# One instruction of 1024 columns or two of 512 for the low part of a convolution tile

## The diff under test

GpSimd's `mov_lo` of a convolution tile is made by one instruction over all 1024 columns. It waits for both halves of `mov_hi` and signals once, so TensorE waits once for the tile, ahead of its first half, and the other waits for `mov_lo` count one signal a tile in place of two. VectorE's `mov_lo` and GpSimd's `sta_lo` stay as they are.

```diff
-        def wait_low(eng, s, h=1):
+        def wait_low(eng, s):
             if lo_on_dve(s):
                 eng.wait_ge(lo_dve, lows(s, True) + 1)
             else:
-                eng.wait_ge(lo_pool, 2 * lows(s, False) + h + 1)
+                eng.wait_ge(lo_pool, lows(s, False) + 1)
...
                 for h in range(2):
-                    wait_low(pe, s, h)
+                    if h == 0:
+                        wait_low(pe, s)
                     part = slice(h * HALF, (h + 1) * HALF)
...
-                for h, _, cols in HALVES:
-                    pool.wait_ge(hi_done, 2 * s + h + 1)
-                    nc.gpsimd.tensor_tensor(mov_lo[:, s % RING_LO, cols], ew[:, c % RING_EW, cols],
-                                            mov_hi[:, s % RING_HI, cols].bitcast(F32), ALU.subtract)\
-                        .then_inc(lo_pool, 1)
+                pool.wait_ge(hi_done, 2 * s + 2)
+                nc.gpsimd.tensor_tensor(mov_lo[:, s % RING_LO, :], ew[:, c % RING_EW, :],
+                                        mov_hi[:, s % RING_HI, :].bitcast(F32), ALU.subtract).then_inc(lo_pool, 1)
```

## What the kernel has to compute

```python
def _adapt_conv(h, edge_weight, W, b, is_last):
    h = h @ W + b
    norm = jnp.linalg.norm(h, axis=-1, keepdims=True)
    nh = h / jnp.maximum(norm, EPS)
    cos = jnp.einsum('bij,bkj->bik', nh, nh)
    ew = edge_weight * cos                         # 1024 x 1024 for each graph
    h = jnp.einsum('bpq,bqc->bpc', ew, h)
    if not is_last:
        h = jax.nn.relu(h)
    return h
```

## The kernel as it stood

| | before |
|---|---|
| device time, median of 3 runs | 820.14 us (815.98 to 823.96) |
| profiled execution | 811.21 us, span 809.4 us |
| TensorE matmul busy | 752.9 us, 93% of the span |
| VectorE busy | 564.1 us, 70% |
| ScalarE busy | 509.6 us, 63% |
| GpSimd busy | 578.3 us, 71% |
| chain that ended last | PE 68%, DVE 13%, ACT 10%, issue 5%, POOL 3% |

### Profiler output for the unedited kernel

The page is one execution under the profiler, slowest core; times in us unless marked ns, Lnnn a source line. Parts: engine busy times, 40 slices in busy tenths (PEclk is TensorE's granted clock), DMA queues, the critical chain, the costliest instruction groups (busy, mean ns, idle before and its releaser), DMA issues.

```text
span 809.4 us, 11770 instructions
## 1 busy us (share of the span) xinstructions
PE 752.9 (93%) x3712; PEld 618.0 (76%) x3712; DVE 564.1 (70%) x1284; ACT 509.6 (63%) x1273; POOL 578.3 (71%) x452
## 2 busy tenths in 40 slices
PE   4958779999899999999999999999989999999997
PEld 3746668887678788888687788888777878888885
DVE  5746556778878666586968775676887966666663
ACT  6743546576785666577767554667678556565562
POOL 1206378893846888897474979988383888889986
PEclk9978999999999999999999999999999999999999
DMA  9980300004453360001643542000454320000001
GB/s 342 326 325 1 130 1 1 1 2 155 161 178 104 104 235 1 1 0 57 210 150 107 181 139 95 1 1 1 159 206 131 108 101 27 0 1 2 1 1 52
DMA packets 34254, 76.91 MB, mean 95 GB/s; under 512 B 1296, under 2 KB 17680, under 8 KB 34192
## 3 DMA queue, kind: packets, MB, share of 16 engines
q1 hardware_dynamic: 34192, 76.16, 27.2%
HBM read 71.96 MB, written 4.19 MB: 94 GB/s over the span
## 4 chain that ended last, share of the span: by engine, by line
PE 68%; DVE 13%; ACT 10%; issue 5%; POOL 3%; DMA 1%; POOLq 0%; ACTq 0%; DVEq 0%
PE gram L370 24%; PE ysum L392 21%; PE ysum L401 11%; PE stage L417 8%; PE stage L419 4%; DVE ew L475 3%; POOL mov_lo L760 2%; ACT mov_hi L638 2%; ACT squares L722 2%; ACT val L656 2%; DVE stage L553 2%; ACT h_sb L656 1%; DVE bn L492 1%; DVE mov_lo L484 1%; DVE pair L508 1%
## 5 line engine op out<-in xcount | busy, mean ns | idle before, releaser
L760 POOL TENSOR_TENSOR mov_lo<-ew,mov_hi 128x512 fp32r<-128x512 f32 x384 | 489.4, 1310 | 175.4 <-ACT mov_hi L638 155.4
L475 DVE SCALAR_TENSOR_TENSOR ew<-gram,rnorm,adjt_sb 128x512 f32<-128x512 f32 x384 | 268.2, 743 | 128.6 <-PE gram L370 110.4
L638 ACT ACTIVATE mov_hi<-ew 128x512 fp32r<-128x512 f32 x384 | 224.7, 629 | 177.2 <-DVE ew L475 117.0
L392 PE MATMUL ysum<-mov_hi,sta_hi 128*128 128x512 f32 x512 | 174.1, 411 | 11.8 <-POOL sta_lo L772 6.5
L392 PE MATMUL ysum<-mov_hi,sta_lo 128*128 128x512 f32 x512 | 164.4, 392 | 0.0
L401 PE MATMUL ysum<-mov_lo,sta_hi 128*128 128x512 f32 x512 | 159.0, 393 | 2.0 <-DVE mov_lo L484 1.3
L370 PE MATMUL gram<-ht_lo,ht_hi 128*128 128x512 f32 x384 | 126.7, 391 | 0.0
L370 PE MATMUL gram<-ht_hi,ht_lo 128*128 128x512 f32 x384 | 123.5, 393 | 1.8 <-DVE ew L475 1.7
L370 PE MATMUL gram<-ht_hi 128*128 128x512 f32 x384 | 122.8, 391 | 0.0
L392 PEld LDWEIGHTS ysum<-mov_hi,sta_hi 128*128 128x128 f32 x512 | 91.1, 190 | 36.7 <-issue 23.9
L401 PEld LDWEIGHTS ysum<-mov_lo,sta_hi 128*128 128x128 f32 x512 | 95.5, 188 | 28.4 <-POOL mov_lo L760 4.5
(11 more groups left out here) (43 smaller groups left out, 623.4 us busy)
## 6 DMA issues: line engine op xcount, KB each, us to landing
adj_sb<-in_adj SPq DMA_DIRECT2D x32, 1024.0 KB, 5.3
adjt_sb<-in_adj_t SPq DMA_DIRECT2D x32, 1024.0 KB, 4.9
x_sb<-in_x SPq DMA_DIRECT2D x8, 512.0 KB, 6.2
out<-x_sb SPq DMA_DIRECT2D x8, 512.0 KB, 3.2
cst<-in_consts SPq DMA_DIRECT2D x1, 640.0 KB, 5.1
```

What stands on the lines that cost most here:

```text
L392: mm = nc.tensor.matmul(ysum[:, part], sta[:, q * P:(q + 1) * P], mov_hi[:, s % RING_HI, part], start=(q == 0 and sta is hi), stop=False)
L475: nc.vector.scalar_tensor_tensor(out=ew[:, c % RING_EW, cols], in0=gram[:, c % 2, cols], scalar=rnorm[plan.cos_index[f, g] % 4][:, q:q + 1 ...
L638: nc.scalar.activation(mov_hi[:, s % RING_HI, cols], ew[:, c % RING_EW, cols], ACT.Copy)\
L760: nc.gpsimd.tensor_tensor(mov_lo[:, s % RING_LO, cols], ew[:, c % RING_EW, cols], mov_hi[:, s % RING_HI, cols].bitcast(F32), ALU.subtract)\
```

## Expected

TensorE was taken to bound most of the convolutions, with GpSimd tight at phase ends. About 0.64 - 0.15 = 0.5 us a phase over 16 phases gave 820.1 + 8 = 828 us, taken as 827.5, range 820 to 833.

## On the chip

New time over old: 1.0508, so slower.

The changed kernel takes 860.91 us (median of 4 runs, 855.81 to 863.81) against 818.06 us (814.85 to 823.96) for the kernel before: a ratio of 1.0508, 95% interval 1.0425 to 1.0592. It is about 43 us slower. The profiled execution took 863.81 us, with a span of 862.0 us. The kernel before scatters more than the edited ones: 19 runs of it beside the first four experiments took 809.7 to 823.5 us with a median of 819.4, or 818.2 without the two that count as slow, so a difference from it is uncertain by several us.

A forecast was written before the change was run, and what follows sets the result against it.

The forecast's parts named there:

- Through most of the convolutions TensorE bounds the kernel.: In the convolutions, matmuls fill nearly all of each 24.7 us phase of eight tiles; GpSimd works 22.6 us of it.
- There is no slack left for a later GpSimd: At a phase's end, TensorE's second product starts at 732.66 us just as GpSimd's second half arrives, about 732.75.
- the estimate of 16 phases x 0.5 us = 8 us: Phase ends: 13 in GpSimd's record and some three before a sum of adj, each losing 0.5 us net.
- The gross cost: At a phase's end, GpSimd starting later and handing over the whole tile loses about 0.64 us a phase.
- The saving: On GpSimd, one instruction's fixed cost per tile comes back: 0.05 to 0.1 us, two tiles before the tight spot.
- The strongest way to the other side: On GpSimd, 1024 columns at once saving 0.3 us or more wins back the late start, last phase 2.5 us shorter: 817 us.

The follow-up runs named there:

- the first four experiments: Changed kernel with one-input `pair` (819.19 us), with one-input `pair` and `nbias` (816.12); kernel before with both (803.77); changed kernel with GpSimd's tile in two short instructions (843.65).

## Afterwards

### Why the prediction was wrong

**Main cause of the measured outcome.** One instruction of 1024 columns on GpSimd runs for 2.4 us where a half ran for 1.3 us, and two small VectorE instructions that read two SBUF tensors each (`pair` in every norm, `nbias` in every layer norm) do not get done while it runs. In the kernel after, 32 of the 40 `pair` started beside a running GpSimd instruction, and all 32 ended 0.02 to 0.03 us after it; the other 8 took 167 to 169 ns. `pair` went from 517 ns to 1535 ns in the mean, 40.7 us over its 40 instances, and it stands in front of `rnorm`, the next `ew`, and TensorE's next `gram` buffer. With `pair` alone made by an instruction of one input, the changed kernel took 819.2 us in place of 860.9: as much came back as the whole loss, part of it a blocking that the kernel before has too. Of the 41.5 us between the two kernels (860.9 and 819.4), 29.2 are the growth of the blocking (with `pair` and `nbias` both at one SBUF input the changed kernel took 44.8 us less, the kernel before 15.6 us less), and 12.3 are the late handover of `mov_lo`, net of GpSimd's cheaper work. It is the length that makes the blocking grow: with the late start and two short instructions in place of the long one it cost 16.8 us. The 12.3 us is firm; the scatter of the kernel before leaves 23 to 36 us for the growth. I had predicted 827.5 us, 820 to 833; the kernel took 860.9.

This agrees with the Trainium skill, "SBUF — State Buffer", section "Who interferes with whom": a VectorE instruction with two SBUF inputs contends with a GpSimd instruction that reads SBUF. The same page of the Trainium skill, section "SBUF: two separate sides", says that whichever of the two starts first holds the shared ports for its whole instruction. The trace bears it out: `pair` ended within 0.03 us of GpSimd's instruction in the phase end at 775 us, while `rec`, with one SBUF input, stayed at 200 ns, and `ew`, which takes one of its two tensors from PSUM, at 742 ns.

**"Through most of the convolutions TensorE bounds the kernel."** Right for the kernel before: its steady phases of 24.7 us are filled with matmuls. But the chain that makes the next phase's norms runs beside it with less slack than I supposed, and I did not look at it. The kernel before already lost 15.6 us through it (5 to 19).

**"There is no slack left for a later GpSimd", and the estimate of 16 phases x 0.5 us = 8 us.** That TensorE would wait for a later `mov_lo` at the end of a phase was right: with `pair` and `nbias` at one SBUF input, and so without the blocking, the changed kernel has such waits in 14 places, 6.5 us in all, and the kernel before in 4 places, 1.6 us in all. The net size of 12.3 us is one and a half times the estimate, and both of its terms were mis-sized. The gross cost was put at 10 us (16 x 0.64; the rows give 0.57 us of later start and 0.09 us between the tile's readiness and TensorE's start, which is 0.66). Measured it is 23 us: that is what a late start and a single handover cost when GpSimd still worked in two short instructions and `pair` and `nbias` had one SBUF input. The saving is larger as well: a tile costs 2.37 us in a row (five in 11.84 us) against 2.51, so 0.14 us a tile in place of 0.05 to 0.1, and going from those two short instructions to the single long one gave back 826.9 - 816.1 = 10.8 us. TensorE's waits for `mov_lo` explain about half of the 23 us (13.6 us against 1.6 us); where the rest arises was not followed.

**The step that failed.** The sum took 820.1 us and added 8 us for the engines that wait for `mov_lo`, and nothing else. It took VectorE's instructions to be independent of how GpSimd's work is cut, and so left out the growth of 29 us. The kernel before had shown it: three VectorE instructions on 128 x 8 elements of nearly the same kind took 517 ns and 425 ns in the mean with two SBUF inputs, and 201 ns with one, and 31 of its 40 `pair`, the one at 725.96 us among them (0.57 us), ended with a GpSimd instruction. That excess is bounded by the length of GpSimd's instruction, which the change took from 1.3 to 2.4 us.

**"The strongest way to the other side", 817 us by a saving of 0.3 us a tile.** The saving was 0.14 us, and even with the blocking away it did not outweigh the late start: the changed kernel was still 12.3 us the slower one.

**A part I did not foresee.** TensorE's clock. The stretch of 43 us around the entry of the next graph had a granted clock of 0.96, where the same work had 1.00 before. In it, just after TensorE had idled 1.59 us and 0.39 us, the clock was at the lower level, 0.50, and two matmuls took 1.20 us in place of 0.71. Over the whole span the granted clock was 0.967 to 0.974 in the runs of the changed kernel, 0.978 to 0.986 in those of the kernel before, and 0.984 to 0.986 in the changed kernel with `pair` and `nbias` at one input. An estimate from the profiled executions, as if TensorE bounded all of the span: the clock withheld 862.0 x 0.033 = 28 us after and 809.4 x 0.014 = 11 us before, so it is at most 17 of the 53 us between these two. Whether the idle time brings the lower clock on was not tested by itself.

### What to carry to other kernels

Before GpSimd's instructions are made longer (or shorter), list VectorE's instructions that read two SBUF tensors and that lie on a dependent chain, the tiny ones above all: each can be held for as long as one GpSimd instruction lasts. Here GpSimd's total fell by 30.7 us while the kernel lost 43 us, so the length counted and not the total. The sign in a profile is a small VectorE instruction whose mean is far above that of its neighbours of the same size and which ends together with a GpSimd one. Giving it one SBUF input (or taking the other from PSUM) is worth a try by itself: in the kernel before, it was worth 15.6 us (5 to 19) with two such instructions, though those replacements left part of the norm out. A replacement that keeps the whole norm was not run.

### What the runs showed of the hardware

- The holding goes the other way, too. In the kernel before, GpSimd's half tile that started at 438.32 us, while VectorE's `mov_lo` of `adj` (two SBUF inputs) ran from 438.01 for 1.22 us, took 2.05 us; the median half takes 1296 ns. All 18 GpSimd halves over 1.4 us in that trace started beside such an instruction, and each ended 1.14 to 1.16 us after it. The rows (the GpSimd row holds this half and the next):

```profile
438.01 1.22 DVE L484 TENSOR_TENSOR mov_lo<-adj_sb,mov_hi 128x1024 fp32r<-128x1024 f32 x1
438.32 3.30 POOL L760 TENSOR_TENSOR mov_lo<-ew,mov_hi 128x512 fp32r<-128x512 f32 x2 [8.85 <-ACT mov_hi L638]
```

- VectorE's hold ends with the one GpSimd instruction in flight, even when the next GpSimd instruction follows at once. With the late handover in two short instructions `pair` took 1191 ns at most, with the long one 2354 ns. The holding stands in the profile as a longer VectorE instruction, and not as idle time or a wait.
- Cutting GpSimd's subtraction into halves costs little: 2 x 1.25 us in a row against 2.37 us whole.
